# Down products in bursts of four blocks, and output banks drained one per step of the next tile

**Profiler page.** One profiled execution on the slowest core, in us unless ns is written; L12 is line 12 of the kernel. 1 busy time (PEld: TensorE's weight loads), 2 busy tenths in 40 slices (PEclk: granted clock), 3 DMA queues, 4 the chain that ended last, 5 costly groups with the idle time before them and its releaser, 6 DMA issues.

```text
span 2967.3 us, 44908 instructions
## 1 busy us (share of the span) xinstructions
PE 2870.6 (97%) x14776; PEld 2205.7 (74%) x14826; DVE 1684.1 (57%) x2486; ACT 1384.6 (47%) x2592; POOL 558.1 (19%) x666
## 2 busy tenths in 40 slices
PE   7999999999999999999999999999999999999997
PEld 5677676776776788887888888888777777767774
DVE  4756757557567435444353534444666666566566
ACT  4856757658568433433343433434343333333331
POOL 2211211112112011203030212213022213113100
PEclk9999999999999999999999999999999999999999
DMA  5323324233234401000010101031101011011001
GB/s 167 79 72 79 86 72 97 70 92 79 72 79 137 155 0 50 15 35 30 20 49 0 49 0 49 0 134 50 57 36 43 1 43 43 0 43 43 0 29 43
DMA packets 51770, 163.22 MB, mean 55 GB/s; under 512 B 8608, under 2 KB 8608, under 8 KB 41888
## 3 DMA queue, kind: packets, MB, share of 16 engines
q1 hardware_dynamic: 51616, 161.26, 17.6%
HBM read 85.73 MB, written 25.17 MB: 37 GB/s over the span
## 4 chain that ended last, share of the span: by engine, by line
PE 78%; issue 13%; DVE 4%; POOL 3%; ACT 1%; DMA 0%; DVEq 0%; POOLq 0%; ACTq 0%; SPq 0%
PE bank L715 33%; PE bank L741 11%; PE bank L427 7%; PE bank L404 5%; PE bank L349 5%; PE bank L458 5%; PE bank L364 3%; PE bank L508 3%; PE bank L875 2%; DVE xr L844 1%; POOL ss L244 1%; PE bank L287 1%; DVE ytmp L841 1%; PE bank L250 1%; POOL sq L236 0%
## 5 line engine op out<-in xcount | busy, mean ns | idle before, releaser
L715 PE MATMUL bank<-h,up 128*128 128x512 f32 x6144 | 1477.8, 396 | 28.4 <-DVE hid L968 15.0
L715 PEld LDWEIGHTS bank<-h,up 128*128 128x128 f32 x6144 | 1156.1, 189 | 297.8 <-DVE hid L968 19.0
L409 DVE TENSOR_REDUCE negmax<-bank 128x1 f32<-128x512 f32 x512 | 351.5, 688 | 147.2 <-PE bank L404 134.0
L420 ACT ACTIVATE P<-bank,negmax 128x512 f32<-128x512 f32 x512 | 351.9, 688 | 146.6 <-DVE negmax L409 143.7
L732 ACT ACTIVATE act<-bank 128x512 f32<-128x512 f32 x256 | 152.5, 596 | 480.6 <-PE bank L715 461.6
L741 PE MATMUL bank<-hidden,dn 128*128 128x512 f32 x1536 | 367.8, 389 | 0.0
L771 DVE TENSOR_TENSOR prod<-bank,act 128x512 f32<-128x512 f32 x128 | 88.5, 691 | 459.1 <-PE bank L715 459.1
L427 PE MATMUL bank<-ident,P 128*128 128x128 f32 x2048 | 315.2, 277 | 20.9 <-ACT PT L439 20.0
L741 PEld LDWEIGHTS bank<-hidden,dn 128*128 128x128 f32 x1536 | 288.6, 188 | 60.0
L427 PEld LDWEIGHTS bank<-ident,P 128*128 128x128 f32 x2048 | 258.0, 143 | 79.3 <-ACT PT L439 20.9
L274 POOL TENSOR_TENSOR nrm<-nrm 128x4 f32<-128x4 f32 x72 | 29.9, 415 | 1491.7 <-DVE nrm L264 1488.0
(11 more groups left out here) (108 smaller groups left out, 2901.0 us busy)
## 6 DMA issues: line engine op xcount, KB each, us to landing
QK<-stage SPq DMA_DIRECT2D x384, 128.0 KB, 2.3
xn<-x SPq DMA_DIRECT2D x24, 1024.0 KB, 4.9
xr<-x SPq DMA_DIRECT2D x24, 1024.0 KB, 4.8
x<-xr SPq DMA_DIRECT2D x16, 1024.0 KB, 4.0
rawB<-wB SPq DMA_DIRECT2D x16, 768.0 KB, 5.8
rawC<-wC SPq DMA_DIRECT2D x16, 512.0 KB, 3.7
out<-xr SPq DMA_DIRECT2D x7, 1024.0 KB, 3.9
rawD<-wD SPq DMA_DIRECT2D x8, 512.0 KB, 5.8
```

What stands on the lines that cost most here:

```text
L409: dve.reduce_max(negmax[:, n:n + 1], bank[S_BANK[n % 3]][:, :], AX.X, negate=True).then_inc(s_nm, 1)
L420: act_.activation(P[:, n % 4], bank[S_BANK[n % 3]][:, :], ACT.Exp, bias=negmax[:, n:n + 1], accum_out=sums[:, n // UN % 2, c:c + 1]).then_ ...
L715: mm = pe.matmul(bank[to][:, :], up[:, p, a, D * half + 128 * kt:D * half + 128 * kt + 128], h[:, par, c, kt], start=(k == 0), stop=(k == 11))
```

**Old kernel.**

| what | value |
|---|---|
| median time, three runs (2959.53 to 2965.13 us) | 2964.1 us |
| span of the profiled execution | 2967.3 us |
| PE busy over the span | 2870.6 us (97%) |
| DVE busy over the span | 1684.1 us (57%) |
| ACT busy over the span | 1384.6 us (47%) |
| PE busy from 2466 to 2588 us (122 us of stage C) | 118.84 us |
| DVE busy in the same stretch | 74.82 us |
| mean DVE times in a step of stage C: split L709, product L968, scale L981, round L988, maximum L977 | 1.305, 0.690, 0.678, 0.428, 0.755 us |
| PE waits from 2100 us on for the product L968 (8 waits) | 14.1 us |
| PE waits for the norm's diagonal, L287 on L282 (7 waits) | 5.4 us |

**Computes.**

```python
scale = cond @ norm_w.T + 1.0
ms = jnp.mean(x * x, axis=-1, keepdims=True)
h = x * (scale[:, None, :] * jax.lax.rsqrt(ms + EPS))
u = h @ up_w.T                       # 512 -> 2 * 2048
val, gate = jnp.split(u, 2, axis=-1)
h = val * jax.nn.gelu(gate, approximate=False)
hq = act_quant(h)                    # per token: round(h * 127 / max|h|) * max|h| / 127
wq = weight_quant(down_w)            # -1, 0, 1 times one scale
return hq @ wq.T + x                 # 2048 -> 512
```

**Change tried.** The down matmuls of four blocks are issued together, in steps 5, 9 and 13 and after step 15, where before each step from 2 on had one block. The rounded blocks get eight buffers instead of four. The four output banks of tile t-2 are drained in steps 1 to 4 of tile t, one bank at the end of each step, where before all four were drained at the end of the tile. ScalarE (ACT) copies the row of factors after step 6, where before it did so between steps 1 and 2. The running maximum has one buffer instead of two, and the inner loops over steps are unrolled. In the drain after the last tile the four outputs that are left over come after the scales.

```diff
--- before.py
+++ after.py
@@ -38,6 +38,8 @@
 MODS = 7
 A_G, A_B, A_A, F_G, F_B, F_A, C_G, ZERO = range(8)
 ROUND = 1.5 * 2.0 ** 23
+BURST = 4
+Q_SLOTS = 2 * BURST
 STACK = 12 * 16
 
 
@@ -128,10 +130,11 @@
         rawC = place("rawC", [128, JT, 2 * D], F, W)
         hid = place("hid", [128, JT - 2, L], F, W + 64 * KB)
         hid01 = place("hid01", [128, 2, 2, L], F, X + 48 * KB)
-        mx = place("mx", [128, 2, L], F, W + 92 * KB)
+        mx = place("mx", [128, L], F, W + 92 * KB)
         wdq = place("wdq", [128, JT, D], BF, X + 16 * KB)
-        q = place("q", [128, 4, L], BF, X + 36 * KB)
-        diag = [place(f"diag{i}", [128, KT, 128], F, X + at * KB) for i, at in enumerate((46, 40))]
+        q = [place(f"q{i}", [128, L], BF, at + KB * (i % 4 if i < 4 else i % 2)) for i, at in
+             enumerate((X + 36 * KB,) * 4 + (X + 46 * KB,) * 2 + (W + 94 * KB,) * 2)]
+        diag = [rdiag, place("diag1", [128, KT, 128], F, X + 40 * KB)]
         rawD = place("rawD", [128, 2, D], F, X + 56 * KB)
         fac = place("fac", [128, L], F, X + 58 * KB)
 
@@ -866,15 +869,16 @@
         def block(j, par):
             return hid01[:, par, j] if isinstance(j, int) and j < 2 else hid[:, j - 2]
 
-        def down(pe, t, j, slot, first=False, last=False):
-
-            pe.wait_ge(s_q, JT * t + j + 1)
-            if first:
+        def down_burst(pe, t, j0):
+
+            if j0 == 0:
                 pe.wait_ge(s_y, KT * (B + t))
-            for m in range(KT):
-                mm = pe.matmul(bank[Y_BANK[m]][:, :], wdq[:, j, 128 * m:128 * m + 128], q[:, slot],
-                               start=first, stop=last)
-            mm.then_inc(s_D, 1)
+            for j in range(j0, j0 + BURST):
+                pe.wait_ge(s_q, JT * t + j + 1)
+                for m in range(KT):
+                    mm = pe.matmul(bank[Y_BANK[m]][:, :], wdq[:, j, 128 * m:128 * m + 128], q[j % Q_SLOTS][:, :],
+                                   start=(j == 0), stop=(j == JT - 1))
+                mm.then_inc(s_D, 1)
 
         def pe_C(pe, t, par, prev=True, cur=True, norm=True):
             T, s = 2 * B + t, JT * (B + t)
@@ -889,7 +893,7 @@
                 pe.wait_ge(s_am, JT * t)
                 for c in range(4):
                     mm = pe.transpose(bank[N_BANK][:, 128 * c:128 * c + 128],
-                                      mx[:, 1 - par, 128 * c:128 * c + 128], ident[:, :])
+                                      mx[:, 128 * c:128 * c + 128], ident[:, :])
                 mm.then_inc(s_mt, 1)
             if cur:
                 value_up(pe, s, 0, par)
@@ -908,13 +912,11 @@
                               start=True, stop=True).then_inc(s_bf, 1)
                 if cur:
                     value_up(pe, s + j, r % 2, par)
-                if prev:
-                    down(pe, t - 1, j - 2, (r - 2) % 4, first=first)
-
-            step(2, 2, first=True)
-            with pe.Fori(0, 2) as i:
-                for r in range(4):
-                    step(4 * i + (3 + r), 3 + r)
+                if prev and j % BURST == 1:
+                    down_burst(pe, t - 1, j - 1 - BURST)
+
+            for j in range(2, 11):
+                step(j, j, first=(j == 2))
             for j in range(11, JT):
                 if norm:
                     if prev and j == 11:
@@ -922,8 +924,7 @@
                     norm_pe(pe, T + 1, j - 1)
                 step(j, j)
             if prev:
-                down(pe, t - 1, JT - 2, 2)
-                down(pe, t - 1, JT - 1, 3, last=True)
+                down_burst(pe, t - 1, JT - BURST)
 
         def act_C(act_, t, par, prev=True, cur=True, norm=True):
             T, s = 2 * B + t, JT * (B + t)
@@ -942,20 +943,18 @@
 
             step(0, 0, j0=True)
             step(1, 1)
-            if prev:
-                act_.wait_ge(s_bf, t)
-                act_.wait_ge(s_y, KT * (B + t - 1))
-                act_.activation(fac[:, :], bank[N_BANK][:, :], ACT.Copy).then_inc(s_fc, 1)
-            if cur:
-                with act_.Fori(0, 2) as i:
-                    for r in range(4):
-                        step(4 * i + (2 + r), r % 2, jp=hid[:, 4 * i + r])
+            for j in range(2, 10):
+                step(j, j % 2)
+                if prev and j == KT + 2:
+                    act_.wait_ge(s_bf, t)
+                    act_.wait_ge(s_y, KT * (B + t - 1))
+                    act_.activation(fac[:, :], bank[N_BANK][:, :], ACT.Copy).then_inc(s_fc, 1)
             for j in range(10, JT):
                 step(j, j % 2, end=(j == JT - 1))
                 if norm:
                     norm_act(act_, T + 1, 1 - par, j, t + 1, C_G, ZERO)
 
-        def dve_C(dve, t, par, prev=True, cur=True, norm=True):
+        def dve_C(dve, t, par, prev=True, cur=True, norm=True, behind=True):
             T, s = 2 * B + t, JT * (B + t)
 
             def product(j, p, jp):
@@ -971,25 +970,25 @@
 
                 dve.wait_ge(s_abs, JT * t + j + 1)
                 if first:
-                    dve.tensor_copy(mx[:, par], act[:, p]).then_inc(s_am, 1)
+                    dve.tensor_copy(mx[:, :], act[:, p]).then_inc(s_am, 1)
                 else:
                     dve.wait_ge(s_am, JT * t + j)
-                    dve.tensor_tensor(mx[:, par], mx[:, par], act[:, p], ALU.max).then_inc(s_am, 1)
+                    dve.tensor_tensor(mx[:, :], mx[:, :], act[:, p], ALU.max).then_inc(s_am, 1)
 
             def scaled(src):
 
                 dve.tensor_tensor(src, src, bank[C_BANK][:, :], ALU.mult).then_inc(s_qm, 1)
 
-            def rounded(j, slot, src, reuse):
+            def rounded(j, src):
 
                 dve.wait_ge(s_qm, JT * (t - 1) + j + 1)
-                if reuse:
-                    dve.wait_ge(s_D, JT * (t - 1) + j - 3)
-                dve.tensor_scalar(q[:, slot], src, ROUND, -ROUND, ALU.add, ALU.add).then_inc(s_q, 1)
-
-            def quantise(j, slot, src, reuse):
+                if j >= Q_SLOTS:
+                    dve.wait_ge(s_D, JT * (t - 1) + j - Q_SLOTS + 1)
+                dve.tensor_scalar(q[j % Q_SLOTS][:, :], src, ROUND, -ROUND, ALU.add, ALU.add).then_inc(s_q, 1)
+
+            def quantise(j, src):
                 scaled(src)
-                rounded(j, slot, src, reuse)
+                rounded(j, src)
 
             def scales():
 
@@ -1007,18 +1006,18 @@
                                          op0=ALU.mult, op1=ALU.mult).then_inc(s_sc, 1)
                 dve.tensor_tensor(diag[1][:, :, :], EYE, spread(afac[:, :]), ALU.mult).then_inc(s_sc, 1)
 
-            def output():
-
-                dve.wait_ge(s_D, JT * t)
-                dve.wait_ge(s_xr, 16 * T)
-                dve.wait_ge(s_fc, t)
-                for m in range(KT):
-                    n = KT * (B + t - 1) + m + 1
-                    dve.wait_ge(s_xo, n - 1)
-                    dve.tensor_tensor(ytmp[:, :], bank[Y_BANK[m]][:, :], fac[:, :],
-                                      ALU.mult).then_inc(s_y, 1)
-                    dve.wait_ge(s_y, n)
-                    dve.tensor_tensor(xr[:, m], xr[:, m], ytmp[:, :], ALU.add).then_inc(s_xo, 1)
+            def output(of, m):
+
+                n = KT * (B + of) + m + 1
+                if m == 0:
+                    dve.wait_ge(s_D, JT * (of + 1))
+                    dve.wait_ge(s_xr, 16 * (2 * B + of + 1))
+                    dve.wait_ge(s_fc, of + 1)
+                dve.wait_ge(s_xo, n - 1)
+                dve.tensor_tensor(ytmp[:, :], bank[Y_BANK[m]][:, :], fac[:, :],
+                                  ALU.mult).then_inc(s_y, 1)
+                dve.wait_ge(s_y, n)
+                dve.tensor_tensor(xr[:, m], xr[:, m], ytmp[:, :], ALU.add).then_inc(s_xo, 1)
 
             def weights_mean():
                 dve.wait_ge(s_wm, 1)
@@ -1047,13 +1046,16 @@
             if prev:
                 scales()
             if not cur:
+                for m in range(KT):
+                    output(t - 2, m)
                 dve.wait_ge(s_bs, t)
                 for j in range(JT + 1):
                     if j < JT:
                         scaled(block(j, 1 - par))
                     if j > 0:
-                        rounded(j - 1, (j - 1) % 4, block(j - 1, 1 - par), j > 4)
-                output()
+                        rounded(j - 1, block(j - 1, 1 - par))
+                for m in range(KT):
+                    output(t - 1, m)
                 return
             if not prev:
                 weights_mean()
@@ -1063,15 +1065,17 @@
                 product(1, 1, 1)
             if prev:
                 dve.wait_ge(s_bs, t)
-                quantise(0, 0, block(0, 1 - par), False)
+                quantise(0, block(0, 1 - par))
             split_up_lo(dve, s + 3, 3, 1, rawC)
             if prev:
                 for j in (1, 2):
-                    quantise(j, j, block(j, 1 - par), False)
+                    quantise(j, block(j, 1 - par))
             else:
                 weights_quantise(1, 1)
             if cur:
```

(24 more changed lines are left out.)

**Outcome.** Slower: a run takes 0.94% more time than it did.

The changed kernel takes 2990.4 us (median; 2988.0 to 2993.3) against 2962.9 us before: 1.0094 times as long, with a 95% interval of 1.0079 to 1.0108. It is 27.5 us slower. Its profiled execution took 2988.0 us, with a span of 2986.2 us. One execution of a later run, the changed kernel with GpSimd delayed, took 4083.4 us at a granted clock of 0.655; the ratios leave it out, and the median of that kernel's ten executions, 2969.1 us, is 2967.5 us without it.

The account below looks back on a forecast made before the run. The prediction took stage C to be bound by TensorE's instruction stream. Head waits +12, norm +11, switches -5, tile 1 and tail -2 made some 16 us slower: 2980 us, range 2963 to 2991 us.

Parts of the forecast that it names:

- Fewer switches save little: Stage C: ten fewer switches per tile to a down block and back, 0.07 us each, save about 5 us.
- The norm's chain loses its filling: Before the norm's spread rows: two down blocks move away, 1.9 us per tile returns as waiting, 11 us over six.
- The waits at the head of a tile: Steps 3 and 4: TensorE waits about 4.7 us for VectorE, step 6 starts 2 us later, 12 us over six tiles.
- Tile 1 and the tail return 2 us: Stage C: tile 1 and the tail, taken to have no backlog, give back about 2 us.
- The way to the other side: VectorE keeps ahead through steps 2 to 4, the norm's wait the only loss: about 2957 us; faster given chance 0.09.

**Why the prediction was right in direction and wrong in size.**

**Main cause.** The change makes TensorE wait at two places in each steady tile of the last stage. At the head of a tile (steps 3 and 4) its waits for VectorE grew from 1.85 us to about 5.2 us in tiles 2 to 6: two down blocks that it worked on there (0.93 us each) are gone, VectorE has the drain to do besides, and GpSimd's squares stretch VectorE's operations. Before the norm's spread rows its wait for GpSimd grew from 0.39 us to between 2.0 and 2.3 us. With the drain put back at the end of the tile the kernel took 2980.4 us: of the 27.5 us some 10 are the drain's and 17 those of the rest of the change, the gathered down blocks above all. With GpSimd's squares moved behind the first burst, the waits at the head fell to 1.8 us and the kernel from 2990.4 to 2969.1 us; with one burst moved into the norm's chain, that wait vanished and the kernel took 2976.2 us; with both of these edits it took 2948.1 us, against 2963 us before.

**Fewer switches save little: right.** The prediction took 0.07 us for a switch from the up product to the down product and back, and 0.7 us per tile for ten fewer. Thirteen gaps of 0.93 us and one of 2.65 us, 14.74 us, became four of 3.51 us, 14.04 us: 0.70 us less per tile, about 5 us in all.

**The norm's chain loses its filling: right.** The prediction said that two down blocks, 1.9 us per tile, would come back as waiting, 11 us in six tiles. The wait grew by 1.6 to 1.9 us in each of the six tiles, 10.3 us together. One reading needs mending: the chain was said to last 8 us from its sum whatever TensorE does. From the sum to the spread rows tile 4 took 7.78 us before and 8.85 us after, and only one down block lay between the two; the other lay just before the sum. But VectorE turns to the norm only after it has done step 10, and from its product of step 10 to the spread rows it is 8.40 us before and 8.59 us after. Counted from there both blocks were filling, and the price came out right. Giving the chain a burst back took 14 us off the changed kernel.

**The waits at the head of a tile: the term that was mis-sized.** The prediction followed VectorE's order, took 4.7 us for the two waits and let step 6 start about 2 us later, 12 us in six tiles. In tile 4 the waits were 3.21 + 2.0 = 5.2 us and step 6 started 3.45 us later; over tiles 1 to 7 this came to 20.8 us. The prediction counted VectorE's operations at 3.86 us per step, with a mean of 0.428 us for the rounding that holds for 56 of its 128 calls in the last stage; the other 72 took 0.579 us. In this stretch, however, they overlap with GpSimd's squares of the next tile's rows: the split of a block took 2.06 us instead of 1.22, the maximum on average 1.10 instead of 0.68, the rounding 0.77 instead of 0.43. An operation with one operand in PSUM kept its 0.68 us. The traces of before showed the same stretching, a maximum of 1.76 us among them, at the same place. The Trainium skill has a rule for this ("SBUF — State Buffer", section "Who interferes with whom"): VectorE and GpSimd share a pair of SBUF ports, so that a VectorE operation with two SBUF inputs blocks against a GpSimd operation that reads SBUF, while one with at most one SBUF input (outside the modes that use two ports) does not. The trace agrees: 1.10 us for the maximum, with both inputs in SBUF, and 0.68 us for the scale, with one in PSUM. The rounding has a single SBUF input and was stretched as well; whether it ran in a mode that uses two ports, no run here shows. In tile 7, where GpSimd has no norm to prepare in either kernel, step 6 started 2.1 us later (26.49 us after the spread scales against 24.38), the size that was forecast. In tile 4 GpSimd's work adds 3.4 us to that stretch in the changed kernel (29.90) and 2.1 us in the kernel before (26.45); this difference is what the term lacked.

**Tile 1 and the tail return 2 us: wrong for tile 1.** The prediction took tile 1, which has no drain to do, for one without a backlog. It waited 3.3 us at its head and became 2.6 us longer (111.28 us against 108.66). The bursts alone leave VectorE short, since steps 2 to 4 now have no down block to keep TensorE busy while VectorE catches up. With the drain back at the tile's end, the changed kernel showed the same 3.3 us in tiles 2 to 6 and took 2980.4 us; the drain adds the other 1.9 us per tile. The tail did return 0.8 us.

**The sum.** Predicted was +12 for the head, +11 for the norm, -5 for the switches, -2 for tile 1 and the tail: 16 us. Between the traces of before and after, from the transposes of tile 1 on, it is 21.0 us in tiles 2 to 6, 2.6 in tile 1, 1.6 in tile 7 and -0.8 after it: 24.4 us. By stretches of a tile the same 24.4 us are +20.8 from the spread scales to step 6, +8.4 from there to the next transposes (the norm's waits less most of the switches), -4.0 from the transposes to the spread scales and -0.8 in the tail. The -4.0 were not foreseen: the prediction held that TensorE did not wait at the tile boundary before, but in tiles 3 and 5 it did, 1.48 and 1.53 us for VectorE's product behind the drain; with the drain put back at its old place such a wait of 1.39 us returned in tile 4. That they offset part of the mis-sized head is luck; without them the time would have been some 2994 us, above the stated range, which ends at 2991 us. The rest of the 27.5 us between the medians lies within the interval of the ratio (0.79% to 1.08%, 23 to 32 us).

**The way to the other side.** The prediction named it as VectorE keeping ahead in steps 2 to 4. It did not in the changed kernel. It nearly did once GpSimd was moved away (waits of 1.8 us, as much as before the change), and with the norm's chain filled as well the kernel then came out 16 us below the one before. Some 3 us of these 16 are TensorE's clock: the kernel before had two stretches at a granted clock of 0.50 in tiles 5 and 6 (12 matmuls in 4.35 and 4.62 us instead of 3.03), about as much as the changed kernel lost on its path, and the kernel with both edits had none from tile 1 to tile 7. So gathered blocks can be faster than single ones; what they were put next to made the change slow.

**What to carry to other kernels.**

Work of the bounding engine that looks like clutter between its main blocks may be what covers another engine's chain: before gathering it, ask at each place that it leaves what the engine will wait for next, and put a gathered burst where such a chain runs. Work moved off a boundary needs slack where it goes; count the receiving engine's operations there by their times in that very stretch of the trace, not by their mean. If a third engine works at the same time, moving that one can give back more than putting the moved work back: delaying GpSimd gave 21 us, the drain at its old place 10 us.

**What the hardware showed that was not expected.**

VectorE's operations took up to three times as long while GpSimd worked on SBUF: a rounding 1.32 us against 0.43, a maximum 1.52 us against 0.68. The rule of the Trainium skill named above covers the maximum, with its two SBUF inputs. Delaying GpSimd by a few steps took the stretching away at the head of the tile (0.684 us for the maximum) and moved it to steps where TensorE does not wait (1.78 us for a maximum).

A short wait of TensorE came with more than its own length here. In five tiles of the kernel with one burst moved into the norm's chain, the granted clock was 0.50 after TensorE had waited 3.21 and 2.05 us, and the 48 matmuls there took 12.76 us against 11.16 us. With both edits, where it waited 0.67 and 1.14 us at that place, the granted clock stayed at 1.00.
